# Weighting v with the tokens in the partitions, and summing the residual and the FFN result in PSUM

## The chip, the cores and the metric

One core of a Trainium2 chip runs the whole program. The metric is the device time of one execution in microseconds (us). A profiled execution comes with it: the span is the time from the first to the last instruction that the profile shows. Engine names are those of the profile: PE (matmuls), PEld (their weight loads), DVE (VectorE), ACT (ScalarE), POOL (GpSimd), SP (the engine that issues all DMAs here).

## The reference

An adaptive layer norm block over 8 batches of 512 tokens and 256 features, 16 heads of 16.

```python
sa, ca, ga, sb, cb, gb = six rows of (silu(c) @ wmod), one set for each batch
ga, gb = sign * max(abs, 0.25)
h = layernorm(x) * (1 + ca) + sa
q, k, v = h @ Wq.T + bq, h @ Wk.T + bk, h @ Wv.T + bv
scores = where(mask, q @ k.T, 0) / 4        # mask: j = i, or j = i - 2**n
attn = softmax(scores)                      # over all 512 tokens, zeros included
x = x + ga * ((attn @ v) @ Wo.T + bo)
h = layernorm(x) * (1 + cb) + sb
x = x + gb * (dequant(quant(h)) @ dequant(quant(weight)).T + bias)
```

The mask keeps ten offsets per token: 0, 1, 2, 4, ..., 256. Every other score is 0, so its softmax weight is the same for the whole row. quant is a 6-bit float with one scale per block of 32.

## The kernel before, in words

A batch is one tile of work. Ten offsets (OFFS, numbered n = 0 to 9) take the place of the full attention matrix. q, k and v lie with the features in the partitions (2 halves of 128) and the 512 tokens along the row. For each offset DVE multiplies q by k moved by the offset, simply a shifted slice along the row (qk_product, L1257). PE sums the products over the 16 features of a head (head_sums, L694, L708); ACT copies the sums out, and PE turns them so that the tokens are in the partitions (scores_by_token, L721, L724, into the PSUM pair ps67). DVE and ACT do the softmax there (softmax_max, L1305 on; softmax_weights).

Then the weights go back: ACT and DVE split them in a high and a low part (L1067, L1332), PE turns them into rows (weight_rows), ACT copies the rows (L1070), and PE spreads each over the features with a selection matrix (broadcast, L763, 11 per batch: ten offsets and REST, the weight of all other tokens). DVE multiplies each spread weight by the shifted slice of v (pv_product, L1357); POOL adds the products up in pv_buf (add, L530), where the start is ACT's product of the REST weight and the sum of v (start_acc, L1046). PE projects with the gated Wo (project, L783), DVE adds x from x_res (residual, L1263), giving x1.

The second half: ACT takes sums and squares of x1 and normalises (sums_after, squares_after, norm_after, L947), POOL modulates, DVE finds the block maxima and quantises (block_maxima, quantise), ACT rounds (quantised), DVE scales back (dequantise), PE turns it (xd_transposes, L807), ACT copies (evacuate_xd, L1037), PE multiplies by the gated FFN weight (ffn, L832), and DVE adds x1 (result, L1295) into outb, which SP stores.

Each engine has its own list of instructions in program order and waits on semaphores. The order is written out by hand, a loop of steps b = -3 to 6 and a tail for the last batch. Step b works on batch b (softmax, products), b + 1 (q, v, qk products, scores), b + 2 (h, k), b + 3 (first layer norm: sums_before, squares_before, norm_before), b - 1 (projection, second norm), b - 2 (block maxima, quantise) and b - 3 (FFN, result). All DMAs go through SP in one order: load_x, load_x_res, load_cols, load_row_ga, load_row_gb, load_rows_mod, the biases, store. PSUM is four pairs of banks: ps01 holds q, ps23 is shared by h, k, v, head sums, weight rows, xd and the FFN; ps45 holds the softmax weights and broadcasts; ps67 the scores, broadcasts and the projection.

In DVE's list of a step the products of the two batches alternate, and the copies for other batches lie in between:

```python
qk(0); softmax_low(b); qk(1); residual(b - 1); pv(0); qk(2); pv(1); block_maxima(b - 2); pv(2)
qk(3); pv(3); qk(4); pv(4); qk(5); pv(5); qk(6); pv(6); result(b - 3, 0); qk(7); qk(8); pv(7)
result(b - 3, 1); qk(9); pv(8); pv(9); quantise(b - 2)
```

## Time and profile before

| | us |
|---|---|
| median of 2 runs (lowest, highest) | 424.34 (422.56, 426.11) |
| the profiled execution | 424.12 |
| its span | 422.4 |
| busy: PE, DVE, POOL, ACT | 337.6, 319.8, 256.1, 192.4 |
| mean granted TensorE clock, share of full speed | 0.89 |

The busy times are sums over the span; matmuls overlap one another, so a busy PE is not PE at its peak. A group of instructions is given with its source line, what it writes and reads, how often it ran, its busy time, the mean of one in ns, and the engine's idle time just before, with the engine that ended it.

### The profile page before, as it was taken

What the parts mean: (1) busy time and instruction counts of PE and PEld (TensorE: products, weight loads), DVE (VectorE), ACT (ScalarE), POOL (GpSimd) and SP (SyncE); (2) the same over time, 40 slices, a digit from 0 to 9 for tenths busy, and PEclk for the clock granted to TensorE, in tenths of its full rate; (3) what the DMA queues carried; (4) which work ended last, traced back from release to release, by engine and by line L of the source; (5) the groups of instructions that cost most, each with busy time, mean ns of one, the idle gap of its engine ahead of it and who ended that gap; (6) DMA issues with size and microseconds to landing.
All of it is one profiled execution on the core that took longest, in us unless ns stands there. A gap on an engine that the chain in (4) does not pass through costs nothing. (4 is left out here: it accounts for less than half of the span.)

```text
span 422.4 us, 4379 instructions
## 1 busy us (share of the span) xinstructions
PE 337.6 (80%) x1367; PEld 185.0 (44%) x1367; DVE 319.8 (76%) x362; ACT 192.4 (46%) x501; POOL 256.1 (61%) x172
## 2 busy tenths in 40 slices
PE   4599879968967797679977997799878767759466
PEld 1333344445326433545354446453643344437244
DVE  7319779799873998598899887988696877694761
ACT  1467855318741784277257732553163224511220
POOL 7101519926697659965997598559849862880310
PEclk9789999989996999699999998999695958588886
DMA  7601120101010100020202011201120111002111
GB/s 236 191 0 52 54 64 2 50 0 62 11 41 25 62 29 24 24 78 28 74 18 81 2 50 33 69 2 50 28 73 0 51 38 50 1 23 66 62 51 50
DMA packets 20313, 20.09 MB, mean 48 GB/s; under 512 B 3041, under 2 KB 18738, under 8 KB 20290
## 3 DMA queue, kind: packets, MB, share of 16 engines
q1 hardware_dynamic: 20290, 19.81, 14.6%
q8 instruction: 11, 0.18, 0.2%
q14 instruction: 12, 0.10, 0.1%
HBM read 15.53 MB, written 4.27 MB: 47 GB/s over the span
## 5 line engine op out<-in xcount | busy, mean ns | idle before, releaser
L530 POOL TENSOR_TENSOR pv_buf<-pv_buf 128x1022 f32<-128x1022 f32 (+4 forms) x70 | 158.1, 2258 | 41.6 <-DVE pv_buf L1357 33.6
L1357 DVE TENSOR_TENSOR pv_buf<-ps,vT 128x1024 f32<-128x1024 f32 (+4 forms) x80 | 88.2, 1106 | 20.1 <-PE ps L763 14.3
L1257 DVE TENSOR_TENSOR prod<-ps,kT 128x1024 f32<-128x1024 f32 (+4 forms) x80 | 87.2, 1106 | 17.1 <-PE ps L665 17.1
L763 PE MATMUL ps<-w_rows,sel_bc 128*128 128x512 f32 x176 | 75.8, 516 | 19.4 <-DVE pv_buf L1357 16.3
L783 PE MATMUL ps<-wo_g,pv_buf 128*128 128x256 f32 x144 | 48.0, 507 | 14.0 <-POOL pv_buf L530 14.0
L763 PEld LDWEIGHTS ps<-w_rows,sel_bc 128*128 128x128 f32 x176 | 30.9, 201 | 55.0 <-issue 26.9
L783 PEld LDWEIGHTS ps<-wo_g,pv_buf 128*128 128x128 f32 x144 | 37.2, 264 | 26.0 <-issue 18.4
L832 PE MATMUL ps<-wf_g,xdT 128*128 128x256 f32 x128 | 38.0, 448 | 0.0
L650 PE MATMUL ps<-hT,wT 128*128 128x512 f32 x64 | 33.6, 657 | 3.7 <-ACT hT L1011 3.7
L1070 ACT ACTIVATE w_rows<-ps 128x512 fp32r<-128x512 f32 x24 | 13.5, 596 | 47.0 <-PE ps L739 47.0
L694 PE MATMUL ps<-prod,sel_sum 128*32 128x512 f32 x256 | 32.3, 627 | 0.6 <-DVE prod L1257 0.6
L665 PE MATMUL ps<-hT,wT 128*128 128x512 f32 x64 | 31.7, 618 | 0.0
L513 POOL TENSOR_TENSOR rstd<-var,minus_half 128x4 f32<-128x4 f32 x8 | 9.0, 1130 | 36.7 <-ACT var L995 21.7
L832 PEld LDWEIGHTS ps<-wf_g,xdT 128*128 128x128 f32 x128 | 27.0, 222 | 8.7 <-issue 4.8
L677 PE MATMUL ps<-hT,wT 128*128 128x512 f32 x64 | 30.0, 593 | 0.0
L1263 DVE TENSOR_TENSOR x<-ps,x_res 128x1024 f32<-128x1024 f32 x8 | 9.8, 1223 | 26.0 <-PE ps L783 26.0
L1295 DVE TENSOR_TENSOR outb<-ps,x 128x512 f32<-128x512 f32 x16 | 10.9, 686 | 22.9 <-PE ps L832 22.9
L506 POOL TENSOR_TENSOR rstd<-var,minus_half 128x4 f32<-128x4 f32 x8 | 8.3, 1033 | 31.7 <-ACT var L968 28.7
L947 ACT ACTIVATE x_norm<-x,shift,rstd 128x256 f32<-128x256 f32 x32 | 16.6, 588 | 17.3 <-POOL shift L515 17.3
L1055 ACT ACTIVATE q<-zq,tie 128x1024 fp8e4<-128x1024 f32 x8 | 9.2, 1148 | 32.2 <-DVE zq L1279 19.0
L489 POOL TENSOR_TENSOR wo_g<-wT,row_ga 128x512 f32<-128x512 f32 x8 | 10.2, 1278 | 21.3 <-PE ps L783 16.8
L807 PE MATMUL ps<-ident,zq 128*128 128x128 f32 x64 | 9.6, 298 | 15.7 <-DVE zq L1285 15.7
(141 smaller groups left out, 559.5 us busy)
## 6 DMA issues: line engine op xcount, KB each, us to landing
x_in<-in_L_attn_x SPq DMA_DIRECT2D x8, 512.0 KB, 3.5
x_res<-in_L_attn_x SPq DMA_DIRECT2D x8, 512.0 KB, 4.1
out_x<-outb SPq DMA_DIRECT2D x7, 512.0 KB, 3.0
rows_mod<-mod_rows SPq DMA_DIRECT2D x8, 256.0 KB, 3.1
pv_buf<-in_L_wmod SPq DMA_DIRECT2D x1, 1024.0 KB, 7.6
row_ga<-mod_rows SPq DMA_DIRECT2D x8, 128.0 KB, 3.7
row_gb<-mod_rows SPq DMA_DIRECT2D x8, 128.0 KB, 3.2
pv_buf<-in_L_wmod SPq DMA_DIRECT2D x1, 512.0 KB, 3.9
```

The lines of the kernel that those rows point to most:

```text
L530: nc.gpsimd.tensor_tensor(dst, dst, src[:, :, o:L], ALU.add).then_inc(s_add, 1)
L650: mm = nc.tensor.matmul(ps23[:, j, :], wT[:, 1, k, P * j:P * j + P], hT[:, k, :], start=(k == 0), stop=(k == NC - 1))
L665: mm = nc.tensor.matmul(ps01[:, j, :], wT[:, 0, k, P * j:P * j + P], hT[:, k, :], start=False, stop=(k == NC - 1))
L677: mm = nc.tensor.matmul(ps23[:, j, :], wT[:, 2, k, P * j:P * j + P], hT[:, k, :], start=(k == 0), stop=(k == NC - 1))
L694: mm = nc.tensor.matmul(ps23[32 * g:32 * g + 32, 1, :], sel_sum[:, which, c, :], prod[:, n, c, :], start=(c == 0 and which == 0), stop=(c ...
L763: mm = nc.tensor.matmul(ps[:, c, :], sel_bc[:, s % 4, c, :], w_rows[:, s // 4, :], start=True, stop=True)
L783: mm = nc.tensor.matmul(ps67[:, k2, col:col + D], pv_buf[:, part, k, P * t:P * t + P], wo_g[:, k, :], start=False, stop=last and t % 2 == ...
L832: mm = nc.tensor.matmul(ps23[:, bank, col:col + D], xdT[:, k, P * t:P * t + P], wf_g[:, k, :], start=False, stop=(t % 2 == 1 and k == NC - 1))
L947: ins = nc.scalar.activation(dst[:, t, :], src[:, t, :], ACT.Identity, scale=rstd[:, t:t + 1], bias=shift[:, t:t + 1])
L1070: nc.scalar.activation(w_rows[:, j, :], ps23[:, j % 2, :], ACT.Copy).then_inc(s_wr, 1)
L1257: nc.vector.tensor_tensor(prod[:, n, :, o:L], ps01[:, :, o:L], kT[:, b % 2, :, 0:L - o], ALU.mult).then_inc(s_prod, 1)
L1357: nc.vector.tensor_tensor(dst[:, :, o:L], ps[:, :, o:L], vT[:, b % 2, :, 0:L - o], ALU.mult).then_inc(s_pv, 1)
```

## The change

v is computed with the tokens in the partitions. ACT first takes the mean over the tokens out of h (centre_h), so the product with Wv gives v less its mean over the tokens (v_base); the mean itself is a one-column matmul of the sum of h (v_means), and it carries the weight of all other tokens and the bias of v. The weights then need neither the REST slot nor the way through rows and broadcasts: DVE multiplies the centred v by the weights as they stand, token by token. For the seven offsets from 1 to 64 v must move across partitions: SP copies v_base by DMA into v_shift, one DMA for the rows that stay in their tile of 128 and one for the rows that cross into the next (shift_v). The offsets 128 and 256 are whole tiles and need no copy. POOL sums the products in pv_buf; PE turns the sum (attention_transposes), ACT copies it out and adds the mean of v (evacuate_attention), and the projection follows.

The projection's PSUM sum starts with the bias and, by a matmul with the identity, x_res; ACT copies it out as x1 while it takes the sums (sums_after). So does the FFN with x1 for the first five batches, and ACT copies the result (store_result); the last ones keep DVE's additions. xd_transposes, ffn, v_means and attention_transposes now use ps67. The tail of the last batch is rewritten: DVE and POOL build two partial sums and DVE merges them.

The diff, cut to what the prediction speaks of:

```diff
+    SHIFTED = [n for n in range(NO) if 0 < OFFS[n] < P]
...
+        h_sum = sb("h_sum", [P, 4, NC])
+        h_off = sb("h_off", [P, NC])
+        h_cen = sb("h_cen", [P, NC, L])
+        v_base = sb("v_base", [P, 2, NT, D])
+        v_shift = sb("v_shift", [P, len(SHIFTED), NT, D])
+        v_mean = sb("v_mean", [P, NC])
+        attnT = w_raw[:, 0:2, :, :].rearrange("p a c k -> p (a c k)").rearrange("p (c l) -> p c l", l=L)
...
+            def shift_v(b, n):
+                i, o = SHIFTED.index(n), OFFS[n]
+                sp.wait_ge(s_v, NC * (b + 1))
+                if b > 0:
+                    sp.wait_ge(s_pv, NO * (b - 1) + n + 1)
+                sp.dma_start(v_shift[o:P, i, :, :], v_base[0:P - o, b % 2, :, :]).then_inc(s_shift[i][0], 16)
+                sp.dma_start(v_shift[0:o, i, 1:NT, :], v_base[P - o:P, b % 2, 0:NT - 1, :]).then_inc(s_shift[i][1], 16)
...
             load_cols(2)
+            for n in SHIFTED:
+                shift_v(0, n)
             load_x(3)
...
+            for b in range(LAST):
+                if has(b - 2):
                     load_rows_mod(b - 1)
-                if has(b - 3) and has(b - 2):
+                if has(b - 3):
                     load_row_gb(b - 2)
-                if has(b - 1) and has(b):
+                shift_v(b + 1, 1)
+                shift_v(b + 1, 2)
+                if has(b + 3):
+                    load_cols(b + 3)
+                shift_v(b + 1, 3)
+                if has(b - 1):
                     load_bias_att(b)
                     load_x_res(b)
-                if has(b) and has(b + 1):
-                    load_row_ga(b + 1)
-                if has(b + 3):
-                    load_cols(b + 3)
+                shift_v(b + 1, 4)
+                load_row_ga(b + 1)
+                shift_v(b + 1, 5)
+                shift_v(b + 1, 6)
+                if has(b - 3):
+                    load_bias_ffn(b - 2)
                 if has(b + 4):
                     load_x(b + 4)
-                if has(b - 3) and has(b - 2):
-                    load_bias_ffn(b - 2)
+                shift_v(b + 1, 7)
                 if has(b - 3):
                     store(b - 3)
...
+                t = tiles_of(n)
+                pool.wait_ge(s_pv, NO * b + n + 1)
+                if n > 1:
+                    pool.wait_ge(s_add, NADD * b + n - 1)
+                dst = pv_buf[:, b % 2, t:NT, :]
+                nc.gpsimd.tensor_tensor(dst, dst, ring(b, n)[:, t:NT, :], ALU.add).then_inc(s_add, 1)
...
+            def v_rows(b):
+
+                pe.wait_ge(s_hcen, b + 1)
                 if b == 0:
                     pe.wait_ge(s_wTe, 3)
                     pe.wait_ge(s_k, NC)
                 else:
...
+                    pe.wait_ge(s_s, 2 * b)
+                    pe.wait_ge(s_k, NC * (b + 1))
+                for k2 in (1, 0):
+                    for t in (2 * k2, 2 * k2 + 1):
+                        col = TILE[t][1]
+                        for k in range(NC):
+                            mm = nc.tensor.matmul(ps23[:, k2, col:col + D], h_cen[:, k, P * t:P * t + P],
+                                                  wT[:, 2, k, :], start=(t % 2 == 0 and k == 0),
+                                                  stop=(t % 2 == 1 and k == NC - 1), skip_group_check=True)
+                    mm.then_inc(s_vp, 1)
+
+            def v_means(b):
+
+                pe.wait_ge(s_hT, NC * (b + 1))
+                if b == LAST:
+                    pe.wait_ge(s_x1, LAST)
+                else:
+                    pe.wait_ge(s_d, b + 2)
+                if has(b - 2) and b + 1 < LAST:
+                    pe.wait_ge(s_xdT, b - 1)
+                for c in range(NC):
+                    for k in range(NC):
+                        mm = nc.tensor.matmul(ps67[:, 0, c:c + 1], wT[:, 2, k, P * c:P * c + P],
+                                              h_sum[:, b % 4, k:k + 1], start=(k == 0), stop=(k == NC - 1))
+                mm.then_inc(s_vmp, 1)
+
+            def attention_transposes(b):
+                pe.wait_ge(s_vm, b + 1)
+                if b == LAST:
+                    pe.wait_ge(s_addl, len(LAST_DVE) + 1)
+                else:
+                    pe.wait_ge(s_add, NADD * (b + 1))
+                for t in range(NT):
+                    for c in range(NC):
+                        mm = nc.tensor.transpose(ps67[:, c, P * t:P * t + P], pv_buf[:, b % 2, t, P * c:P * c + P],
+                                                 ident[:, :])
+                mm.then_inc(s_attp, 1)
...
+                pe.wait_ge(s_att, b + 1)
                 for k2 in range(2):
                     nc.tensor.matmul(ps67[:, k2, :].rearrange("p (t c) -> p t c", c=D), ones3[:, 0:P],
                                      bias_att[:, :].unsqueeze(1).broadcast_to([NSPLIT, 2, D]), start=True, stop=False)
...
-            def project_part(part, last):
-
+                if b < LAST:
+                    pe.wait_ge(s_xres, 16 * b + 16)
+                    for k2 in range(2):
+                        nc.tensor.matmul(ps67[:, k2, :].rearrange("p (t c) -> p t c", c=D), ident[:, :],
+                                         x_res[:, 2 * k2:2 * k2 + 2, :], start=False, stop=False)
...
+                ps = ps67 if b < TAIL else ps23
                 if half_ == 0:
                     pe.wait_ge(s_bffn, 16 * b + 16)
                     pe.wait_ge(s_xdT, b + 1)
...
+                    if b < TAIL:
+                        pe.wait_ge(s_x1, b + 3)
                     else:
...
+                        pe.wait_ge(s_s, 2 * B)
                         pe.wait_ge(s_outb, 2 * b)
-                elif b < TAIL:
-                    pe.wait_ge(s_outb, 2 * b + 1)
-                nc.tensor.matmul(ps23[:, bank, :].rearrange("p (t c) -> p t c", c=D), ones3[:, 0:P],
+                nc.tensor.matmul(ps[:, half_, :].rearrange("p (t c) -> p t c", c=D), ones3[:, 0:P],
                                  bias_ffn[:, :].unsqueeze(1).broadcast_to([NSPLIT, 2, D]), start=True, stop=False)
+                if b < TAIL:
+                    nc.tensor.matmul(ps[:, half_, :].rearrange("p (t c) -> p t c", c=D), ident[:, :],
+                                     x1[:, b % NX1, 2 * half_:2 * half_ + 2, :], start=False, stop=False)
...
+                if pre:
+                    v_rows(b + 1)
+                if has(b - 1):
+                    v_means(b - 1)
+                    attention_transposes(b - 1)
+                if ahead:
+                    h_transposes(b + 2, 1)
+                    h_transposes(b + 2, 0)
                 if has(b - 1):
                     project(b - 1)
...
                 if ahead and b != -1:
                     k_rows(b + 2, 1)
...
                     k_rows(b + 2, 0)
                 if b == -1:
                     weight_transposes(3)
...
+                if b == 1:
+                    weight_transposes(4)
                 if pre:
                     head_sums(b + 1, 0)
                 if post:
                     ffn(b - 3, 0)
...
                     ffn(b - 3, 1)
                 if pre:
                     head_sums(b + 1, 1)
...
                     head_sums(b + 1, 2)
...
                     scores_by_token(b + 1)
...
+                act.wait_ge(s_yp, b + 1)
+                for t in range(NT):
+                    ins = nc.scalar.activation(x1[:, b % NX1, t, :], by_token(ps67)[:, t, :], ACT.Identity,
+                                               accum_out=sum2[:, t:t + 1])
+                ins.then_inc(s_x1, 1)
...
+            def store_result(b):
+                if b > 0:
+                    act.wait_ge(s_out, 16 * b)
+                for half_ in range(2):
+                    act.wait_ge(s_ffp, 2 * b + half_ + 1)
+                    nc.scalar.activation(outb[:, 2 * half_:2 * half_ + 2, :],
+                                         ps67[:, half_, :].rearrange("p (t c) -> p t c", c=D),
+                                         ACT.Copy).then_inc(s_outb, 1)
...
+            def centre_h(b):
+
+                act.wait_ge(s_hT, NC * (b + 1))
+                if b > 0:
+                    act.wait_ge(s_vp, NC * b)
+                    act.wait_ge(s_hcen, b)
+                nc.scalar.activation(h_off[:, :], h_sum[:, b % 4, :], ACT.Copy, scale=-1.0 / L).then_inc(s_hoff, 1)
+                act.wait_ge(s_hoff, b + 1)
+                for c in range(NC):
+                    ins = nc.scalar.activation(h_cen[:, c, :], hT[:, c, :], ACT.Identity, bias=h_off[:, c:c + 1])
+                ins.then_inc(s_hcen, 1)
...
+            def evacuate_attention(b):
+                act.wait_ge(s_vmp, b + 1)
+                if b > 0:
+                    act.wait_ge(s_att, b)
+                for c in range(NC):
+                    ins = nc.scalar.activation(v_mean[:, c:c + 1], ps67[:, 0, c:c + 1], ACT.Identity, scale=1.0 / L,
+                                               bias=bias_cols[:, NC + c:NC + c + 1])
+                ins.then_inc(s_vm, 1)
+                act.wait_ge(s_vm, b + 1)
+                act.wait_ge(s_attp, b + 1)
+                if b > 0:
+                    act.wait_ge(s_yp, b)
+                for c in range(NC):
+                    ins = nc.scalar.activation(attnT[:, c, :], ps67[:, c, :], ACT.Identity, bias=v_mean[:, c:c + 1])
+                ins.then_inc(s_att, 1)
...
+                    evacuate_v(b + 1)
                 if norm1:
                     squares_before(b + 3)
-                if main:
-                    evacuate_v(b + 1)
-                    start_acc(b)
+                if has(b - 1):
+                    evacuate_attention(b - 1)
                 if ahead:
                     h_modulated(b + 2, 1)
                     h_modulated(b + 2, 0)
+                    evacuate_k(b + 2, 1)
+                    evacuate_k(b + 2, 0)
+                    centre_h(b + 2)
                 if has(b - 1):
                     sums_after(b - 1)
-                if ahead:
-                    evacuate_k(b + 2, 1)
-                    evacuate_k(b + 2, 0)
+                if b == 1:
+                    evacuate_weight(4)
                 if has(b - 1):
                     squares_after(b - 1)
                 if norm1:
                     norm_before(b + 3)
-                if has(b - 1):
-                    norm_after(b - 1)
+                if has(b - 3):
+                    store_result(b - 3)
 
                 act.wait_ge(s_sp, 2 * (b + 1) + 1)
                 if b >= 0:
...
                 nc.scalar.activation(s2_sb[:, :], ps23[:, 0, :], ACT.Copy).then_inc(s_s, 1)
                 if b == -1:
                     norm_before(2)
+                if has(b - 1):
+                    norm_after(b - 1)
...
+                if n in SHIFTED:
+                    i = SHIFTED.index(n)
+                    if b == 0:
+                        dve.wait_ge(s_const, CONST_ALL)
+                    dve.wait_ge(s_shift[i][0], 16 * b + 16)
+                    dve.wait_ge(s_shift[i][1], 16 * b + 16)
+                    v_n = v_shift[:, i, :, :]
+                else:
+                    v_n = v_base[:, b % 2, 0:NT - t, :]
+                weights = w[:, t:NT, SLOT[n], :].unsqueeze(3).broadcast_to([P, NT - t, HEADS, DH])
+                nc.vector.tensor_tensor(dst[:, t:NT, :].rearrange("p t (h e) -> p t h e", e=DH),
+                                        v_n.rearrange("p t (h e) -> p t h e", e=DH), weights,
                                         ALU.mult).then_inc(s_pv, 1)
...
+                pv(0)
                 qk(0)
-                if main:
-                    softmax_low(b)
                 qk(1)
-                if has(b - 1):
-                    residual(b - 1)
-                pv(0)
+                pv(1)
                 qk(2)
-                pv(1)
+                pv(2)
                 if has(b - 2):
                     block_maxima(b - 2)
-                pv(2)
                 qk(3)
                 pv(3)
                 qk(4)
...
                 pv(5)
                 qk(6)
                 pv(6)
-                if has(b - 3):
-                    result(b - 3, 0)
                 qk(7)
                 qk(8)
+                qk(9)
                 pv(7)
-                if has(b - 3):
-                    result(b - 3, 1)
-                qk(9)
                 pv(8)
                 pv(9)
```

## Rows read from the trace of the kernel before

**Rows 1.** The page, part 1: busy us (share of the span) and instructions of each engine.

```profile
PE 337.6 (80%) x1367; PEld 185.0 (44%) x1367; DVE 319.8 (76%) x362; ACT 192.4 (46%) x501; POOL 256.1 (61%) x172
```

**Rows 2.** One line's instructions, softmax_max: ns min/median/max, first and last start.

```profile
L1305 DVE TENSOR_REDUCE ps<-ps x8: 886/886/900, 47.1 to 336.8; 128x64 f32<-128x704 f32 x8
```

**Rows 3.** Windows, step 4 and a tail stretch: PE, PEld, DVE, ACT, POOL busy, clock, DMA, GB/s.

```profile
208.60:249.60 41.00, 35.88 (x165) 19.88 (x164) 36.17 (x40) 24.17 (x66) 32.68 (x19) 1.00 0.12 39
...
344.30:350.60 6.30, 6.30 (x19) 5.04 (x19) 1.75 (x2) 1.09 (x2) 0.57 (x1) 0.58 0.19 64
```

**Rows 4.** Groups by line, whole kernel, DVE and POOL.

```profile
L530 POOL TENSOR_TENSOR pv_buf<-pv_buf 128x1022 f32<-128x1022 f32 (+4 forms) x70 | 158.1, 2258 | 41.6 <-DVE pv_buf L1357 33.6 <-POOL pv_buf L530 5.0
L1357 DVE TENSOR_TENSOR pv_buf<-ps,vT 128x1024 f32<-128x1024 f32 (+4 forms) x80 | 88.2, 1106 | 20.1 <-PE ps L763 14.3 <-POOL pv_buf L530 5.8
...
L1295 DVE TENSOR_TENSOR outb<-ps,x 128x512 f32<-128x512 f32 x16 | 10.9, 686 | 22.9 <-PE ps L832 22.9
...
L1263 DVE TENSOR_TENSOR x<-ps,x_res 128x1024 f32<-128x1024 f32 x8 | 9.8, 1223 | 26.0 <-PE ps L783 26.0
...
L1332 DVE TENSOR_TENSOR w_split<-ps,w_split 128x768 fp32r<-128x768 f32 x8 | 7.6, 947 | 0.9 <-ACT w_split L1067 0.9
```

**Rows 5.** Timeline of PE in step 4: start, us, line, what, [idle before].

```profile
209.23 1.98 PE L665 MATMUL ps<-hT,wT 128*128 128x512 f32 x4
211.84 1.09 PE L807 MATMUL ps<-ident,zq 128*128 128x128 f32 x8 [0.62 <-DVE zq L1285]
...
215.04 3.69 PE L783 MATMUL ps<-wo_g,pv_buf 128*128 128x256 f32 x16 [1.58 <-POOL pv_buf L530]
...
221.40 1.88 PE L677 MATMUL ps<-hT,wT 128*128 128x512 f32 x4
...
240.04 1.99 PE L832 MATMUL ps<-wf_g,xdT 128*128 128x256 f32 x8
241.96 1.93 PE L694 MATMUL ps<-prod,sel_sum 128*32 128x512 f32 x16
...
244.48 1.07 PE L708 MATMUL ps<-prod,sel_sum 128*32 128x512 f32 x8
...
246.76 1.00 PE L724 MATMUL ps<-fold,s_sb 128*128 128x64 f32 x8
```

**Rows 6.** Groups by line, whole kernel, ACT.

```profile
L947 ACT ACTIVATE x_norm<-x_in,shift,rstd 128x256 f32<-128x256 f32 x32 | 16.5, 587 | 10.1 <-POOL shift L508 9.9
...
L964 ACT ACTIVATE dump<-x_in,negmean 128x256 f32<-128x256 f32 x28 | 13.9, 497 | 0.2
...
L1011 ACT ACTIVATE hT<-ps,cols 128x512 f32<-128x512 f32 x16 | 12.2, 781 | 5.5 <-PE ps L638 5.4
...
L955 ACT ACTIVATE dump<-x_in 128x256 f32<-128x256 f32 x28 | 11.2, 401 | 0.3 <-DMA x_in<-in_L_attn_x 0.3
...
L1037 ACT ACTIVATE xdT<-ps 128x512 f32<-128x512 f32 x16 | 8.6, 591 | 18.9 <-PE ps L807 18.9
```

**Rows 7.** DMA: page part 3, the packets of 10 to 11 us, and a load.

```profile
q1 hardware_dynamic: 20290, 19.81, 14.6%
...
DMA packets 104, 0.43 MB, mean 426 GB/s; under 512 B 0, under 2 KB 0, under 8 KB 104
...
x_in<-in_L_attn_x SPq DMA_DIRECT2D x8, 512.0 KB, 3.5
```

**Rows 8.** Timeline of SP's queue, 28 to 100 us: start, us to issue, line.

```profile
39.88 0.34 SPq L334 DMA_DIRECT2D cols<-mod_cols  x1
...
51.77 0.33 SPq L349 DMA_DIRECT2D row_ga<-mod_rows  x1
```

**Rows 9.** Timelines of PE and DVE in the tail, 325 to 423 us.

```profile
344.35 6.29 PE L783 MATMUL ps<-wo_g,pv_buf 128*128 128x256 f32 x16
...
352.61 2.35 DVE L1357 TENSOR_TENSOR pv_buf<-ps,vT 128x1024 f32<-128x1024 f32 x2 [0.70 <-PE ps L763]
...
391.50 1.22 DVE L1263 TENSOR_TENSOR x<-ps,x_res 128x1024 f32<-128x1024 f32 x1 [6.25 <-PE ps L783]
```

425 lines of the change are left out of this document (130 added, 295 removed).

## The prediction

> **What bounds the kernel now.** I read the page's busy shares first [rows 1]. No engine is full over the span, so the shares alone name no bound. The starts of the score reduction (softmax_max, once per batch) cut the span into stages [rows 2]: 47.1 us of head, seven steps in 289.7 us (41.4 each), and 85.6 us from the last start to the end of the 422.4 us span. The profiled execution took 424.12 us, so 1.7 us lie around the span; its time is within 0.1% of the median of the runs, 424.34. The busy times of one of the quick steps [rows 3], with PE's clock granted in full (1.00), show VectorE (DVE) at 36.2 of 41.0 us and TensorE (PE) at 35.9. The groups by line say for whom [rows 4]: the residual waited 26.0 us in all for the projection, the result adds 22.9 us for the FFN, the weighted products 14.3 us for the broadcast matmuls. So DVE leads a step, and PE work in front of it stretches it. The timeline of one step on PE and the groups of ScalarE (ACT) [rows 5, 6] give the prices below.
>
> **DVE and GpSimd (POOL).** DVE loses the residual (1.22 us) and two result adds (2 x 0.69) in a step, the subtraction of the high part (0.95) and one small product: together some 3.7 us. It gains whole tiles: eight products of 1024 elements, one of 768 and one of 512, about 11.4 us against 11.0 (88.2/8). Each product still has one operand in SBUF and one in PSUM, as now, so I keep 1.2 us for a full one; the inner broadcast of the weights from PSUM is not shown; its price lies between 1.1 (today's mean) and, an assumption, double that, 2.2, and up to 2.0 each would hide in the 8 us below. So 36.2 becomes about 33 us. POOL drops the merge and adds whole tiles: nine adds of at most 2.26 to 2.4 for ten, about 20.5 for 22.6, so 32.7 [rows 3] becomes 30.6. Neither can then bound a step of 41 us, and DVE would save 8 us per step if its scores came in time. They do not, for the following reason.
>
> **PE and ACT as one chain.** PE loses 22 broadcast matmuls and 12 transposes per step. It gains eight transposes (1.1, as for the quantised tile), four one-column matmuls for the mean of v (1.0, the price of the four folding ones, which also load 128 columns each), and four identity matmuls of 512 columns in fp32: a pair of those is 1.88 us in the v rows, so 0.9 each. ACT loses five copies and the weighted start, and gains the centring of h (two passes of 512, at 0.69 to 0.78), two copies of the attention, two of the result, and small instructions. What matters is the order. PSUM pair ps67 now serves, in series within one step: scores, transposed xd, mean of v, attention, projection, FFN, and scores again. Each fp32 matmul stands twice in the trace. From the end of scores_by_token(b) = 0, in a full step (b = 3, 4), all at the full clock [rows 5, 6]:
> PE q_rows to 4.5 (twice 1.98 and the biases, 0.3 each); xd_transposes to 5.5; v_rows, eight matmuls of 256 priced like the projection (3.69), to 9.2; v_means to 10.2. ACT copies v at 9.9, then does squares_before (13.9/7 and two small ones, 2.5) to 12.4 and the mean to 12.8. Only now attention_transposes, to 13.9, the copy to attnT, 15.2, and project: bias 0.6, identity 1.8, 3.7, to 21.4. k_rows follow in PE's order, twice 1.88, to 25.1; ACT copies k to 25.9, centres h to 27.5, and only then runs sums_after to 29.2 (four at 0.40), which is now the copy that frees ps67. ffn(b-3) waits for that: two halves of 0.3 + 0.9 + 2.0, to 35.7. Head sums 1 and 2 are queued behind ffn: 1.93 and 1.07, to 38.7; the copy 0.6, scores_by_token 1.5, hand-overs 0.1: 41.0. A full step is 41 us, as the fast steps are now. The added wait is that of ffn on x1(b-1); behind it stand the head sums, for them waits ACT's score copy, and for that DVE. Step 2 has no ffn: 36.5 (after sums_after, ACT's squares_after, 2.5, norm_before, 2.1, and the score copies end last). Step 5 has no squares_before: 38.6. Step 6 has no k rows and no centring: 33.5, DVE's own length. Steps 2 to 6 sum to 190.6 us.
>
> **Head and tail.** Two centrings, sums of h and one copy less put ACT 2.4 us later: first scores at 49.5. Step 0 then takes 28.5 (DVE's products and PE's scores, no quantising) and step 1 36.8 (five more us of DVE for the FFN weight, no block maxima): third scores at 114.8. In the tail the products start after the weights, without the projection in front: before, the first was at 352.61, 15.8 after the last scores, with a projection of 6.29 ahead of it at a granted clock of 0.58 [rows 3, 9]; now at 6.7. The merge and the attention's transposes, copy and whole projection come after the products, and ffn(5) stands ahead of them in PE's queue. I get the last residual 44 to 52 us after the scores instead of 54.7 (391.50), and take 7 us saved: a tail of 78.6.
>
> **The shifts.** Fourteen DMAs per batch copy about 3.5 MB from SBUF to SBUF. No row shows such a copy, nor one of 127 rows. The nearest rows: 512 KB over 128 partitions lands in 3.5 us, and while only rows of 4 KB moved, the 16 engines together did 426 GB/s, 26.6 per engine; over the kernel 19.81 MB took 14.6% of 16 engines' span, 20.1 GB/s per engine [rows 7]. Lengths of 128, 112, 96 and 64 rows split into 16 equal shares. 127 is prime: in equal shares it is one share of 127, that is 520 KB in 19.6 us at 26.6 GB/s, against 3.5 if it is spread. 126 gives 14 shares, 124 four (4.8 us). I take equal shares, which is the choice on which most hangs; bounds 3.5 and 25.9 us (20.1 GB/s). The Trainium skill says the same of such a transfer (DMA: Bandwidth & Descriptors, Why a DMA increments its semaphore by 16 and not by 1): a copy runs on the largest number of engines up to 16 that divides the row counts, and on 127 rows that is one. By that rule the sum is the one below; without it, it is the first rival's; no run here shows it yet.
> Where does it bite? Everything on SP's queue has a share on that one engine and goes behind: x_in(b+4) lands 35.1 us after the first shift is issued (29.8 of shift shares at 26.6 GB/s, 3.0 for its share of the two x loads, 2.3 of gate row and landing, an estimate). In a full step the issue is at 11.4 (product 1 done), the landing at 46.5, 5.5 into the next step; sums_before may start as late as 6.0 before ACT's copy of v moves. So steps hide it, by 0.5 us. The first two do not. The seven shifts of batch 0 stand on SP between load_cols(2) (39.88 before) and load_x(3) and ahead of the spill of the rows (row_ga at 51.77) [rows 8]. The engine is busy from 40.7 to 71.4, x_in(3) lands at 74 instead of 55.7 (norm_before(2), which frees the buffer, comes some 4 us later than now, and the load takes 3.5), and ACT, in order, holds evacuate_v(1), h and k behind sums_before(3): second scores at 91.7 instead of 78.0. The spill ends at 75.5, so SP reaches shift_v(1, 1) at 80.2, x_in(4) lands at 113.2, and the third scores come 30.6 later, at 143.8 instead of 114.8. Steps 2 and 3 lose 1.5 and 1.3 more. Last scores: 143.8 + 190.6 + 2.8 = 337.2, against 336.8 now. With 78.6 and 1.7: 417.5, say 418.
>
> **Rivals.** One: the 127 rows are spread, or the late x is no hindrance: 114.8 + 190.6 + 78.6 + 1.7 = 386. For it: the other DMAs of 128 rows are fast. Two, on the slower side: the single engine moves SBUF to SBUF nearer 20.1 GB/s. The 29.8 us become 39.4, and x lands 44.7 after the issue. From 37.1 on (41 less 3.9, the way from x over v to the next issue), that is below 24.9 GB/s, the loop x, v, shift, x sets the step, here at 48.6 us. Third scores at 165, last at 387: 467. For it is only the mean over small packets. Three: PE's clock falls while ffn and the attention wait; a projection was 6.29 us at a clock of 0.58, most of the stretch at the lower of the two levels, against 3.69 at 1.00 [rows 3, 5, 9], and with ffn and k rows a step gains 5 us: 418 + 25 = 443. Against it: the waits on PE are under 3 us each, as now. Four: only part of the late x is lost, the gain in steps remains: 396 to 406.
>
> **How the numbers follow.** Forecast 0.55 (its own range 406 to 432: the tail's bounds, 3 to 10 us, and one or two us per step), rival one 0.20, two 0.09, three 0.08, four 0.08. The range, 384 to 438, leaves out rival two and half of rival one. 2% (8.5 us) is about what a measurement of this kernel tells from no change: below 416 lie rivals one and four and a quarter of the forecast's case, 0.42; within it 0.42; above 433 rivals two, three at the most: 0.16.
>
> **What would show it.** Right: the DMA issues give the 127-row copy about 20 us to landing and the others of a step far less; the first ACT sums on x_in(3) and x_in(4) wait for DMA by 15 to 20 us; the DVE busy time of a step near 33; the FFN matmuls wait for ACT's x1, and DVE for the score matmuls, by several us per step; the last score reduction starts near 337. Wrong: a 127-row copy landing in 4 us, or steps well under 38 us with DVE near full (the chain is then mis-laid), or DVE products above 1.3 us, or GpSimd's adds stretched beyond 2.4 us.

## The result: 445.8 us, slower by 5%

The changed kernel takes 445.78 us (median of 11 runs, 444.15 to 447.29), the kernel before 425.0 us in the same call (10 runs, 422.0 to 426.14): a ratio of 1.050, with a 95% interval of 1.047 to 1.053. The forecast was 418, the range 384 to 438. The profiled execution took 445.03 us and its span is 443.3, so 1.7 us lie around it, as before. Where some executions of a kernel were over 1.5% slower than its fastest, the medians below count them and the ratios don't.

The page of the changed kernel, parts 1 and 3, answers to [rows 1, 7]:

```profile
PE 312.1 (70%) x1315; PEld 182.9 (41%) x1315; DVE 298.8 (67%) x332; ACT 186.2 (42%) x508; POOL 237.0 (53%) x168
...
q1 hardware_dynamic: 28858, 48.13, 36.7%
```

Every compute engine does less than before, DVE by 21 us, POOL by 19, PE by some 25, and the kernel is 21 us longer: it waits more. The DMA queue's packets take two and a half times the share. The windows between the starts of the score reduction (answers to [rows 2, 3]; columns: stretch, length, busy PE, PEld, DVE, ACT, POOL, granted clock, DMA share, GB/s) show where:

```profile
43.23:95.72 52.49, 26.25 (x103) 12.61 (x102) 26.95 (x29) 14.93 (x40) 20.17 (x13) 0.71 0.37 101
95.72:154.27 58.55, 32.15 (x137) 18.49 (x136) 30.51 (x34) 20.98 (x64) 24.83 (x16) 0.74 0.42 119
154.27:194.44 40.17, 28.55 (x133) 17.80 (x132) 32.27 (x32) 21.99 (x65) 28.90 (x17) 0.85 0.37 109
194.44:245.35 50.91, 41.05 (x163) 23.74 (x162) 34.88 (x34) 22.89 (x68) 31.20 (x18) 0.81 0.42 124
245.35:290.01 44.66, 37.41 (x163) 22.01 (x162) 34.13 (x33) 23.98 (x69) 29.98 (x17) 0.89 0.41 122
290.01:327.03 37.02, 33.25 (x163) 19.81 (x162) 32.23 (x34) 18.52 (x47) 28.13 (x14) 1.00 0.28 90
327.03:362.25 35.22, 32.16 (x146) 18.57 (x145) 32.94 (x34) 14.31 (x38) 27.12 (x14) 0.90 0.43 128
362.25:443.30 81.05, 50.41 (x176) 35.12 (x176) 51.51 (x62) 21.08 (x49) 35.05 (x19) 0.70 0.28 86
```

The last two steps, which load no x_in, are quick (37.0 and 35.2 us). The first five load one, and no engine is busy for more than 84% of any of them: in the first two DVE is busy for half of 52.5 and 58.6 us. The view of waits names the releaser. Its rows on DMA (us in total, times, longest):

```profile
ACT dump L896 <- DMA x_in<-in_L_attn_x: 73.3, 5, 27.9
DVE pv_buf L1322 <- DMA v_shift<-v_base: 16.4, 5, 8.3
```

ACT's timeline at the first four of the waits for x_in (start, us, line, what, idle before):

```profile
76.86 0.42 ACT L896 ACTIVATE dump<-x_in 128x256 f32<-128x256 f32 x1 [27.94 <-DMA x_in<-in_L_attn_x]
120.81 0.42 ACT L896 ACTIVATE dump<-x_in 128x256 f32<-128x256 f32 x1 [22.22 <-DMA x_in<-in_L_attn_x]
164.18 0.42 ACT L896 ACTIVATE dump<-x_in 128x256 f32<-128x256 f32 x1 [7.03 <-DMA x_in<-in_L_attn_x]
208.36 0.42 ACT L896 ACTIVATE dump<-x_in 128x256 f32<-128x256 f32 x1 [11.03 <-DMA x_in<-in_L_attn_x]
```

Before, ACT waited 0.3 us in all for x_in [rows 6]. Now it stands 73.3 us with all its later work behind it. SP's queue (start, us that the issue takes) answers to [rows 8]; L358 is a shift's copy inside a tile, L359 the one across tiles that follows it, L318 the load of x_in, L381 the spill of the rows, L337 a load that waits for that spill:

```profile
34.63 0.75 SPq L358 DMA_DIRECT2D v_shift<-v_base  x1
35.42 8.13 SPq L359 DMA_DIRECT2D v_shift<-v_base  x1
...
60.41 0.59 SPq L318 DMA_DIRECT2D x_in<-in_L_attn_x  x1
61.05 0.57 SPq L381 DMA_DIRECT2D mod_rows<-x  x1
77.04 0.35 SPq L337 DMA_DIRECT2D row_ga<-mod_rows  x1
...
81.47 0.71 SPq L358 DMA_DIRECT2D v_shift<-v_base  x1
82.22 8.52 SPq L359 DMA_DIRECT2D v_shift<-v_base  x1
...
107.31 1.51 SPq L318 DMA_DIRECT2D x_in<-in_L_attn_x  x1
```

The first shift of a batch is issued at 34.63, 81.47, 123.50, 166.87 and 212.02, and the sums over x_in start 39.3 to 42.2 us later, in all five steps alike (the fifth at 253.30). From there the next shift follows in 2.7 to 4.6 us. That is a loop, x to v to shift to x, of 42 to 47 us, and it sets the steps: from the third start of the score reduction to the sixth they average 45.2 us, the loop's last three rounds 44.7. What happens inside it, by the packets moved in three windows (38 to 42, 106 to 110 and 116 to 120 us):

```profile
DMA packets 24, 0.10 MB, mean 25 GB/s; under 512 B 0, under 2 KB 0, under 8 KB 24
...
DMA packets 384, 1.00 MB, mean 251 GB/s; under 512 B 76, under 2 KB 145, under 8 KB 384
...
DMA packets 57, 0.10 MB, mean 25 GB/s; under 512 B 7, under 2 KB 40, under 8 KB 57
```

At both ends of the loop one engine works alone, at 25 GB/s (the DMA share there is 0.06 and 0.07, one engine of 16); in the middle all move, at 251 GB/s where the loads of before did 426 [rows 7].

### The profile page after: what moved, and what is told of

It is laid out like the page before. It is cut to its first block and busy times, and to the rows that moved or that the text cites. A ratio compares the mean times of both kernels' runs of the same rounds, so it can differ in the third digit from the quotient of the medians.

```text
span 443.3 us, 4342 instructions
## 1 busy us (share of the span) xinstructions
PE 312.1 (70%) x1315; PEld 182.9 (41%) x1315; DVE 298.8 (67%) x332; ACT 186.2 (42%) x508; POOL 237.0 (53%) x168
## 5 line engine op out<-in xcount | busy, mean ns | idle before, releaser
L520 POOL TENSOR_TENSOR pv_buf<-pv_buf 128x1024 f32<-128x1024 f32 (+2 forms) x63 | 137.9, 2189 | 65.8 <-DVE pv_buf L1322 60.7
L1322 DVE TENSOR_TENSOR pv_buf<-v_shift,ps 128x1024 f32<-128x1024 f32 x56 | 67.7, 1211 | 24.9 <-DMA v_shift<-v_base 16.4
L896 ACT ACTIVATE dump<-x_in 128x256 f32<-128x256 f32 x28 | 11.3, 402 | 73.3 <-DMA x_in<-in_L_attn_x 73.3
L811 PE MATMUL ps<-wf_g,w_raw 128*128 128x256 f32 x128 | 37.7, 446 | 2.2 <-POOL wf_g L494 2.2
L641 PE MATMUL ps<-hT,wT 128*128 128x512 f32 x64 | 32.4, 654 | 3.8 <-ACT hT L963 3.8
L657 PE MATMUL ps<-hT,wT 128*128 128x512 f32 x64 | 33.8, 653 | 0.0
L811 PEld LDWEIGHTS ps<-wf_g,w_raw 128*128 128x128 f32 x128 | 28.0, 226 | 12.9 <-issue 6.3
L773 PE MATMUL ps<-wo_g,w_raw 128*128 128x256 f32 x128 | 30.7, 395 | 0.0
L773 PEld LDWEIGHTS ps<-wo_g,w_raw 128*128 128x128 f32 x128 | 26.2, 205 | 9.8 <-issue 6.5
L674 PE MATMUL ps<-wT,h_cen 128*128 128x256 f32 x128 | 29.0, 380 | 0.0
L485 POOL TENSOR_TENSOR wo_g<-wT,row_ga 128x512 f32<-128x512 f32 x8 | 10.2, 1272 | 30.3 <-PE ps L773 30.3
L674 PEld LDWEIGHTS ps<-wT,h_cen 128*128 128x128 f32 x128 | 23.9, 190 | 5.2 <-issue 2.3
L702 PEld LDWEIGHTS ps<-ident,pv_buf 128*128 128x128 f32 x64 | 10.5, 192 | 35.2 <-ACT v_mean L999 35.1
L767 PE MATMUL ps<-x_res,ident 128*128 128x512 f32 x28 | 22.8, 961 | 0.6 <-DMA x_res<-in_L_attn_x 0.6
## 6 DMA issues: line engine op xcount, KB each, us to landing
x_in<-in_L_attn_x SPq DMA_DIRECT2D x8, 512.0 KB, 11.2
```

Source lines behind the costliest of these rows:

```text
L520: nc.gpsimd.tensor_tensor(dst, dst, ring(b, n)[:, t:NT, :], ALU.add).then_inc(s_add, 1)
L641: mm = nc.tensor.matmul(ps23[:, j, :], wT[:, 1, k, P * j:P * j + P], hT[:, k, :], start=(k == 0), stop=(k == NC - 1))
L657: mm = nc.tensor.matmul(ps01[:, j, :], wT[:, 0, k, P * j:P * j + P], hT[:, k, :], start=False, stop=(k == NC - 1))
L674: mm = nc.tensor.matmul(ps23[:, k2, col:col + D], h_cen[:, k, P * t:P * t + P], wT[:, 2, k, :], start=(t % 2 == 0 and k == 0), stop=(t % 2 ...
L702: mm = nc.tensor.transpose(ps67[:, c, P * t:P * t + P], pv_buf[:, b % 2, t, P * c:P * c + P], ident[:, :])
L767: nc.tensor.matmul(ps67[:, k2, :].rearrange("p (t c) -> p t c", c=D), ident[:, :], x_res[:, 2 * k2:2 * k2 + 2, :], start=False, stop=False)
```

## Experiments

Each edit is against the changed kernel where nothing else is said. Line numbers move with the edits.

**The shares of the copies.** 112 rows first, then the rest:

```diff
-sp.dma_start(v_shift[o:P, i, :, :], v_base[0:P - o, b % 2, :, :]).then_inc(s_shift[i][0], 16)
+cut = {1: 112, 4: 112}.get(o, 0)
+if cut:
+    sp.dma_start(v_shift[o:o + cut, i, :, :], v_base[0:cut, b % 2, :, :]).then_inc(s_shift[i][0], 16)
+sp.dma_start(v_shift[o + cut:P, i, :, :], v_base[cut:P - o, b % 2, :, :]).then_inc(s_shift[i][0], 16)
...
-dve.wait_ge(s_shift[i][0], 16 * b + 16)
+dve.wait_ge(s_shift[i][0], 16 * pieces * (b + 1))
```

> Only the shifts by 1 and by 4 change: their copies of 127 and 124 partitions are each sent as 112 rows and the rest (15 and 12 rows); nothing else. Theory A (one engine): the 127-row copy runs on one DMA engine (in the changed kernel's trace 24 packets of 4 KB in 4 us, 25 GB/s, between 38 and 42 us), and what is queued behind it, x_in above all, lands late; ScalarE waits 73.2 us in five steps for x_in and the rest of the step follows. Then those waits fall under 20 us in all, no shift's issue takes over 3 us of SP, the first scores of the third batch start near 120 us instead of 154, full steps take 37 to 41 us, and the whole 390 (384 to 402). Theory B (the chain over the two PSUM banks sets the step, the wait for x_in only lies beside it): steps stay at 41 to 51 us and the time at 430 to 446. Theory C (the bytes themselves: 3.5 MB of copies per batch, at the 223 to 234 GB/s that the trace shows from 54 to 62 us, are 15 us of all engines, whatever the spread): x_in still lands over 10 us after its issue, and the time is 420 to 440.

Measured: 389.5 us, 0.915 of before (0.909 to 0.922); the profiled execution took 386.8. Some of its windows (first two steps, a full one, the sixth):

```profile
42.85:74.28 31.43, 26.45 (x103) 12.29 (x102) 26.43 (x28) 15.05 (x40) 20.00 (x14) 0.84 0.72 198
74.28:110.03 35.75, 27.95 (x137) 16.09 (x136) 30.43 (x34) 20.89 (x64) 24.62 (x16) 0.95 0.54 146
...
146.21:190.75 44.54, 39.25 (x163) 22.08 (x162) 33.61 (x34) 23.15 (x68) 32.27 (x19) 0.86 0.45 120
...
232.54:269.56 37.02, 33.25 (x163) 19.81 (x162) 32.23 (x33) 18.52 (x47) 28.14 (x14) 1.00 0.52 140
```

And its wait for x_in, from the view of waits:

```profile
ACT dump L901 <- DMA x_in<-in_L_attn_x: 8.8, 2, 5.8
```

The bytes are the same, and 56 us are gone: 43.9 of the 58.2 us of span in the first two steps, 13.2 in the next three. Theory A holds, though the full steps took 44.5 and 41.8 us where 37 to 41 were expected. B falls; C falls too, since x_in now lands 4.8 us after its issue at the median instead of 11.2. Only the shift by 1 split, the 124 rows left on four shares:

```diff
+cut = {1: 112}.get(o, 0)
```

> As the first, but only the shift by 1 is split (112 and 15 rows); the 124-row copy of the shift by 4 stays as it is. Theory A with the 127-row copy alone to blame: within 3 us of the run with both split. If the 124-row copy (SP held 5.5 us at the issue behind it) counts too: 396 to 410, between the two. Theories B and C: as the changed kernel, 430 to 446.

Measured: 401.6 us (0.944, 0.940 to 0.948). So, split in this order, the 127 rows cost 44 us and the 124 rows 12. And the dose raised, 113 of the 126 rows on one engine as well:

```diff
+cut = {2: 113}.get(o, 0)
```

> The changed kernel, with the shift by 2 made worse: its copy of 126 rows is sent as 113 rows and 13 rows. Same bytes; by theory A 113 rows go to the same single engine as the 127, so that it has 240 packets of 4 KB per batch instead of 127 (at 160 ns each 38 us instead of 20). Theory A: x_in lands some 18 us later in the steps that load one, five of them, and the time rises by 60 to 100 us, to 505 to 545. Theories B and C (same bytes, same chain): 444 to 456.

Measured: 575.6 us (1.353, 1.348 to 1.359), 30 us beyond the upper end. The row of its waits (in all, times, longest):

```profile
ACT dump L901 <- DMA x_in<-in_L_attn_x: 154.4, 5, 44.0
```

Its first shifts are issued at 34.70, 97.68, 157.80 and 218.21, and the sums over x_in start 57.4 to 58.3 us later each time: the same loop, 17 us longer. I had counted only the five steps that load an x_in; those grew by 83 us, as expected. The sixth grows as well, from 37.0 to 47.5 us (373.09 to 420.55), the seventh by 13.6 and the tail by 22.8, and DVE waits 89.4 us in all for v_shift.

**Is there a threshold?** Half the dose, 61 rows on one engine:

```diff
+cut = {1: 66}.get(o, 0)
```

> The changed kernel with the shift by 1 cut into 66 rows and 61 rows: 61 is prime too, so one engine has 61 packets of 4 KB of it per batch (9.8 us at 160 ns) instead of 127. With 0 such rows the kernel took 401.6 us, with 127 it took 445.8, with 240 it took 575.6. Theory D (a loop with a threshold: x_in lands a fixed time after the first shift is issued, and sets the step only where that time is beyond about 37 us; it was 39 to 42 us with 127 rows, so it would be near 32 with 61): steps fall back to those of the run without, only the first two steps keep some of the loss, 402 to 412 in all. Theory E (every row on the one engine costs the same, with nothing to hide it): on the straight line from 401.6 to 445.8, 420 to 426.

Measured: 416.6 us (0.981, 0.973 to 0.988; four times between 412.1 and 419.7), between the two. The windows of its steps 3 to 5:

```profile
174.50:218.75 44.25, 39.00 (x163) 22.07 (x162) 34.79 (x34) 22.89 (x68) 31.22 (x18) 0.87 0.48 133
218.75:260.43 41.68, 36.39 (x163) 22.22 (x162) 32.24 (x34) 24.32 (x69) 31.07 (x17) 0.92 0.48 135
260.43:297.45 37.02, 33.25 (x163) 19.81 (x162) 32.23 (x34) 18.52 (x47) 28.14 (x14) 1.00 0.41 116
```

And the same of the kernel without such rows (only the shift by 1 split):

```profile
159.66:204.31 44.65, 39.36 (x163) 22.12 (x162) 33.59 (x33) 23.11 (x68) 32.25 (x19) 0.86 0.52 136
204.31:246.11 41.80, 36.51 (x163) 22.05 (x162) 32.25 (x34) 24.37 (x69) 31.01 (x17) 0.92 0.49 134
246.11:283.13 37.02, 33.25 (x163) 19.82 (x162) 32.23 (x34) 18.51 (x47) 28.14 (x14) 1.00 0.48 118
```

They are equal to 0.4 us, although x_in lands 31.6 to 35.1 us after the first shift and ACT still waits for it. So the full steps do have the threshold of theory D, between 35 and 39 us; its total was too low, because the first two steps lose 9.4 and 3.3 us to those without, and the third 1.8. The 127 rows alone, with nothing behind them:

```diff
-for n in SHIFTED:
-    shift_v(0, n)
+shift_v(0, 1)
...
-shift_v(b + 1, 2)
...
-if n in SHIFTED:
+if n == 1:
     i = SHIFTED.index(n)
```

> The changed kernel with the shift by 1 alone, its 127 rows on one engine as in the change; the products of the shifts by 2 to 64 read the unshifted v and their twelve DMAs are left out, so the output is not the reference's. Without any shift DMA the kernel took 387.8 us, without the 127 rows on one engine 401.6, with all 445.8. Theory D (the copy of 20 us alone is hidden in a step; only with the shares of the other shifts behind it on the same engine does x_in land beyond 37 us): from the third step on as without shifts, and some 5 and 10 us lost in the first two, 396 to 407. Theory E (each of the 127 rows on one engine costs, whatever stands behind them): near 387.8 + 44 = 432, 425 to 438.

Measured: 401.9 us (0.948, 0.942 to 0.954), as theory D had it: 14 us over the kernel without any shift DMA. One copy of 20 us is no harm in a full step (44.7 and 41.8 us, as without any); with the other shifts behind it on the same engine it is. The kernel without any, all fourteen DMAs left out and the products reading the unshifted v:

```diff
-            def shift_v(b, n):
...
-                    v_n = v_shift[:, i, :, :]
+                    v_n = v_base[:, b % 2, :, :]
```

> The changed kernel without its fourteen shift DMAs: every product of the shifts by 1 to 64 reads the unshifted v instead (same size, same instructions on the engines), so the output is not the reference's. It says what the shifts still cost once they are spread (389.5 us). If spread shifts lie beside other work altogether: 384 to 392. If their volume still costs (SP busy 0.6 to 1.4 us at each of the issues, 235 GB/s in all, x_in landing 4.8 us after its issue at the median instead of 3.5, and ScalarE waiting 8.8 us for it): 372 to 383.

Measured: 387.8 us (0.916, 0.911 to 0.920). The spread shifts cost 1.7 us of 389.5, which is within the spread of the runs: they lie beside other work.

**The queue or the engine?** x_in issued by ScalarE, its loads taken out of SP's list:

```diff
 norm(x_in, x_norm, rstd1, shift1, s_xnorm)
+if has(b + 1):
+    act.wait_ge(s_xnorm, b + 1)
+    nc.scalar.dma_start(x_in[:, :, :], x[b + 1].rearrange("(t p) c -> p t c", p=P)).then_inc(s_xin, 16)
```

> The changed kernel, with the loads of x_in issued from ScalarE's queue, right after the layer norm that frees the tile, instead of from SP's queue between the shifts; the shifts stay as they are. If the harm lies in the order of SP's queue (SP held 8 us at one issue, x_in issued late and put behind the 127-row copy's packets): x_in is issued up to 17 us earlier, lands within 6 us, ScalarE's waits for it fall under 15 us, and the time comes to 400 to 415. If it lies in the shared engine, whatever queue feeds it: x_in still lands 10 to 20 us after its issue, and the time stays at 430 to 446. Theory B: 430 to 446 with the waits gone.

Measured: 427.2 us (1.004, 1.001 to 1.007), between the two cases. x_in still takes 11.2 us to land, but is issued earlier (at 47.08 instead of 60.41 in the head), and ACT's waits for it fall to 22.8 us. Others take its place:

```profile
DVE pv_buf L1316 <- DMA v_shift<-v_base: 34.9, 11, 10.5
```

So taking x_in out of SP's queue was worth 19 us; the other 38 down to the spread kernel went only with the shares on the loaded engine.

**The copies alone.** Added to the kernel before, after its last store:

```diff
+h2_rows = h2[:, :, :].rearrange("p t c -> p (t c)")
+for i, (to, rows) in enumerate(((0, 128), (1, 112), (1, 127), (4, 124), (0, 128))):
+    sp.dma_start(zq[to:to + rows, :], h2_rows[0:rows, :]).then_inc(s_alone, 16)
+    sp.wait_ge(s_alone, 16 * (i + 1))
```

> The kernel before, unchanged, with five copies from SBUF to SBUF added on SP's queue after its last store, rows of 4 KB, each waited for before the next: 128 rows in place, 112 rows shifted by one partition, 127 rows shifted by one, 124 rows shifted by four, and the 128 again. Nothing else moves at that time, so each copy's price is seen alone. The prediction's terms: 127 rows in one share 19.6 us at 26.6 GB/s, 124 rows in four shares 4.8 us, 112 and 128 rows in 16 shares 1.1 and 1.3 us of transfer, each plus about 2 us around it (from 0.5 MB landing in 3.5 us, an estimate). If copies from SBUF to SBUF on all 16 engines go at the 234 to 251 GB/s that the traces of the changed and the spread kernel show while several of them are queued, then 112 and 128 rows take 1.9 and 2.2 us of transfer instead, and the rate belongs to such copies; if they go at 426 GB/s alone, it belongs to the crowd. The span grows by 35 to 45 us.

Measured: 468.7 us (one time), 43 more than the kernel before beside it. The packets inside the first four copies (windows 425.6 to 426.8, 428.6 to 430.2, 433 to 453 and 455 to 462 us):

```profile
DMA packets 122, 0.50 MB, mean 416 GB/s; under 512 B 0, under 2 KB 0, under 8 KB 122
...
DMA packets 109, 0.43 MB, mean 266 GB/s; under 512 B 5, under 2 KB 5, under 8 KB 109
...
DMA packets 122, 0.50 MB, mean 25 GB/s; under 512 B 0, under 2 KB 0, under 8 KB 122
...
DMA packets 112, 0.45 MB, mean 64 GB/s; under 512 B 2, under 2 KB 2, under 8 KB 112
```

128 rows in place go at 416 GB/s (the fifth copy, the same again, as fast), 112 rows shifted by one at 266, the 127 rows at 25 for 20 to 21 us, the 124 at 64 in this window and for some 8 us in all. The DMA share in the last three windows is 0.96, 0.06 and 0.23, that is 16, one and four engines. The low rate is thus not the crowd's: it is there with one copy alone, about 16 GB/s for each engine where several shift rows, against 25 for one. That the shift makes it, and not that 112 rows are fewer than 128, is likely but not shown: no copy of 112 rows in place was run.

**The other half of the change.** On the kernel with both splits, the sums back on DVE:

```diff
-nc.tensor.matmul(ps67[:, k2, :].rearrange("p (t c) -> p t c", c=D), ident[:, :],
-                 x_res[:, 2 * k2:2 * k2 + 2, :], start=False, stop=False)
...
 pv(5)
+if has(b - 1):
+    residual(b - 1)
...
 qk(9)
+if has(b - 3):
+    result(b - 3, 0)
```

> The spread kernel (both splits), with the other half of the change undone: no identity matmuls; VectorE adds the residual (between the products 5 and 6) and the FFN result (around product 7) from PSUM, ScalarE only sums x1 as before and copies no result. Per full step PE loses 4 x 0.9 us, ScalarE 1.2, VectorE gains 1.22 + 2 x 0.69 = 2.6 and stands in order for the projection and the FFN. If moving the sums off VectorE is part of what makes 389.5: 398 to 412. If a step is set by the chain over the PSUM pair, so that the identity matmuls cost what the adds saved: 382 to 394.

Measured: 381.9 us (0.900, 0.893 to 0.906), 8 less than with the sums in PSUM; the intervals do not overlap. Moving both sums to PE and ACT is a loss in this kernel, where ACT copies x1 late. Next, on the same base, ACT's copy of x1 ahead of k and the centring:

```diff
+if has(b - 1):
+    sums_after(b - 1)
 if ahead:
     evacuate_k(b + 2, 1)
     evacuate_k(b + 2, 0)
     centre_h(b + 2)
-if has(b - 1):
-    sums_after(b - 1)
```

> The spread kernel, with ScalarE's copy of x1 (which frees the PSUM pair for the FFN) ahead of the two copies of k and the centring of h instead of behind them. The prediction's chain has the projection done at 21.4 us of a step, the x1 copy ending at 29.2 behind k and the centring, and the FFN waiting for it. If that chain sets the full steps (44.5 and 41.8 us in the spread kernel): the FFN starts some 2 to 4 us earlier in four steps, 376 to 384. If VectorE or GpSimd sets them: 387 to 393.

Measured: 379.4 us, four times between 370.9 and 381.1; all of them lie below the four of the spread kernel (386.8 to 391.8). On this kernel, with both splits and the early copy, two more edits, each by itself. Only the FFN's sum back on DVE:

```diff
-nc.tensor.matmul(ps[:, half_, :].rearrange("p (t c) -> p t c", c=D), ident[:, :],
-                 x1[:, b % NX1, 2 * half_:2 * half_ + 2, :], start=False, stop=False)
...
+result(b - 3, 0)
```

> The kernel with both splits and the early x1 copy (379.4 us median, one run of 370.9), with the FFN's residual alone back on VectorE: no identity matmul for x1, no copy of the result by ScalarE, two adds of 0.69 us around product 7 instead. Four steps have an FFN. If the chain over the PSUM pair still sets them, each gets up to 2 us shorter by the two identity matmuls (0.95 each at the full clock), less where VectorE is already full (32.6 of 33.5 us in the last one): 366 to 376. If VectorE's 1.4 us more, in order behind the FFN, count: 378 to 386.

Measured: 373.8 us (0.882, 0.877 to 0.887). The times (370.7 to 382.5) overlap those of the kernel with the early copy, so what this edit adds to it is not shown by them. Its two full steps, which took 44.5 and 41.8 us in the spread kernel:

```profile
147.27:185.35 38.08, 34.72 (x159) 21.09 (x158) 34.03 (x36) 22.29 (x66) 32.02 (x18) 0.91 0.51 141
185.35:222.82 37.47, 33.27 (x159) 20.50 (x158) 35.70 (x36) 23.19 (x67) 30.28 (x18) 0.95 0.52 149
```

PE in the first of them, in the spread kernel (above) and here (below): the start of the FFN and of the head sums behind it.

```profile
179.53 0.37 PE L807 MATMUL ps<-bias_ffn,ones 3*128 3x512 bf16 x1 [1.93 <-ACT x L926]
185.72 1.92 PE L724 MATMUL ps<-prod,sel_sum 128*32 128x512 f32 x16
...
175.83 0.38 PE L807 MATMUL ps<-bias_ffn,ones 3*128 3x512 bf16 x1
180.31 1.92 PE L724 MATMUL ps<-prod,sel_sum 128*32 128x512 f32 x16
```

The FFN takes 6.2 us with its identity matmuls and 4.5 without, and the wait of 1.93 us for ACT's x1 is gone. So both lay on the chain that ends in the scores. Whether the attention's sum in PSUM still costs anything once ACT copies early, no run says. And on the kernel with the early copy, the copies of 126 and 120 rows split as well:

```diff
+cut = {1: 112, 2: 112, 4: 112, 8: 112}.get(o, 0)
```

> The kernel with both splits and the early x1 copy, with the copies of 126 and 120 rows split too (112 rows and 14 or 8), so that all shifts' first pieces are 112 rows or fewer in shares of 16. If 14 and 15 shares are as good as 16: as the kernel without these two splits, 370 to 381, two more DMAs on SP per batch costing nothing. If the two engines left out, or the two more issues (0.6 to 1.4 us of SP each), matter: 3 to 6 us to either side of it.

Measured: 375.8 us (0.880, 0.872 to 0.888), six times between 369.8 and 381.4, which can't be told from the kernel with the early copy alone: no difference between 14 or 15 shares and 16 is seen. With either of these two edits the change is 12% faster than the kernel before.

## Why the prediction was wrong

**What held.** DVE's busy time is 32.2 to 34.9 us in the last five steps (forecast 33), POOL's 27 to 31 (30.6). The groups that answer to [rows 4]:

```profile
L520 POOL TENSOR_TENSOR pv_buf<-pv_buf 128x1024 f32<-128x1024 f32 (+2 forms) x63 | 137.9, 2189 | 65.8 <-DVE pv_buf L1322 60.7
...
L1322 DVE TENSOR_TENSOR pv_buf<-v_shift,ps 128x1024 f32<-128x1024 f32 x56 | 67.7, 1211 | 24.9 <-DMA v_shift<-v_base 16.4 <-POOL pv_buf L520 8.4
```

A product with the broadcast weights costs 1.21 us (taken at 1.2, bounds 1.1 and 2.2). The chain over ps67 runs in the order laid out: the sixth step is 37.0 us (38.6), with the added wait where it was put, though it is 1.9 us and not the several that I named as a sign. PE's timeline there, answering to [rows 5]:

```profile
304.98 3.62 PE L773 MATMUL ps<-wo_g,w_raw 128*128 128x256 f32 x16
...
315.81 0.37 PE L802 MATMUL ps<-bias_ffn,ones 3*128 3x512 bf16 x1 [1.93 <-ACT x L921]
```

The projection ends 18.6 us into the step (18.9 by the forecast's chain less its squares), the FFN waits for ACT's x1. That this chain could be shortened was not weighed: the kernels with the early copy and with sums on DVE show it. Two other signs missed: ACT waits 27.9 and 22.2 us for the first two late x_in (15 to 20), and the last score reduction starts at 362.3 us (near 337).

**The unhindered sum held as a whole.** Rival one, the same terms without the late x, gave 386; the spread kernel took 389.5 us, its profiled execution 386.8. That closeness is luck in part, as inside misses cancel: the head is 42.9 us and not 49.5 (it became 4 us shorter than before [rows 2], not 2.4 longer); the first two steps 31.4 and 35.8 (28.5, 36.8); the full steps 44.5 and 41.8 (41), at a granted clock of 0.86 and 0.92 where I took the full one (in the first of them the q rows and the identity pair of the projection take 10.1 us, in the sixth step, at 1.00, 5.9); the tail 82.4 (78.6). The changed kernel's own tail is 81.1; two rows of DVE in it answer to [rows 9]:

```profile
369.25 1.22 DVE L1322 TENSOR_TENSOR pv_buf<-v_base,ps 128x1024 f32<-128x1024 f32 x1
...
412.34 1.23 DVE L1225 TENSOR_TENSOR x<-ps,x_res 128x1024 f32<-128x1024 f32 x1 [4.61 <-PE ps L773]
```

The first product starts 7.0 us after the last scores (6.7), the last residual 50.1 (44 to 52). So the tail saved 4.5 us, not 7.

**Equal shares held.** 127 rows moved on one engine, 20 us at 25 GB/s. The Trainium skill (DMA: Bandwidth & Descriptors, Why a DMA increments its semaphore by 16 and not by 1) says that such a copy runs on the largest number of engines up to 16 that divides the row counts; the runs agree, as rates (25, 64, 266 GB/s on 127, 124 and 112 rows), as DMA shares of one, four and 16 engines, and as times (445.8, 401.6 and 389.5 us with one and four shares taken away in turn).

**The step that failed** is "x_in(b+4) lands 35.1 us after the first shift is issued (29.8 of shift shares at 26.6 GB/s ...)", and with it "So steps hide it, by 0.5 us". Measured are 39.3 to 42.2 us. The term that was mis-sized is the 29.8. The 127 rows in it were priced nearly right, 19.6 us against 20 to 21 at 25 to 26 GB/s. The other shares on that engine, 10.2 us at 26.6 GB/s, were not: if they go at the 266 GB/s of the lone shifted copy, 16.6 for one engine, they take 16.3. That makes 35.1 + 6.1 + about 1 = 42, an estimate at the upper end of what was measured, since the trace gives no rate for this engine by itself while others move. At 25 GB/s throughout the sum would be 37.0, already the point where the loop begins to bind. The rate came from a load out of HBM [rows 7], and the bounds that I carried (26.6 and 20.1) didn't reach down to it. The Trainium skill (SBUF — State Buffer, Summary: rules for kernel authors) has transfers inside SBUF estimated at 436 GB/s; the copy in place, at 416, agrees, the shifted one, at 266, does not, and the measurement decides.

Forecast and measurement by stage: head 49.5 and 43.2; steps 42.2 and 52.5, 52.1 and 58.6, 38.0 and 40.2, 42.3 and 50.9, 41.0 and 44.7, 38.6 and 37.0, 33.5 and 35.2; tail 78.6 and 81.1. The differences sum to 27.6 us, and 417.5 + 27.6 is the profiled 445. By the spread kernel the late x costs 43.9 us in the first two steps, where I had 29, and 13.2 in the next three, where I had 2.8.

**The rivals.** What came is rival two's mechanism, the loop, from the point that I had named: beyond 37.1 us it sets the step, and 61 rows (35.1 at most) against 127 rows (39.3 at least) bracket that. It came at a price between the forecast's and its own (44.7), less for the rate of one engine alone, which stayed at 25, than (by the estimate above) for the rate when several shift rows. I gave it 0.09, because I judged its two halves, one engine and all, by one number. Rival three, the clock, came in part: it lengthened the spread kernel's full steps, as said. In the changed kernel it is there as a follower: PE idles behind ACT in the first two steps and is granted 0.71 and 0.74, against 0.84 and 0.95 in the spread kernel. How much of the 43.9 us that is was not measured by itself.

## What to carry to other kernels

Before a copy is added, look at its row count: 127 partitions, a prime number, were one DMA engine's work, and whatever shared that engine was late with it; cutting it into a multiple of sixteen and a rest took 56 us off here, for two more issues per batch. Price a transfer by a row of its own kind (from where to where, and whether it changes the partition), and compare the landing with the loop that it closes, not only with the wait in front of it. When an engine is relieved, ask which chain its work joins: the sums, put back on DVE, took 8 us off.

## What was not expected of the hardware

- The DMA that SP issues right behind a copy of 127 rows holds SP for 7.8 to 8.5 us (in one step it is the second one behind; 11.5 for the last batch), the one behind 124 rows for 4.5 to 5.6 (0.3 for the small loads in [rows 8]); with 113 more rows on that engine an issue takes 16.4 to 17.6; in the spread kernel the shifts' issues in the head take 0.6 to 1.4. So a narrow copy delays its queue at the issue too.
- A copy from SBUF to SBUF that moves rows by one partition runs at 266 GB/s on all engines (112 rows), one in place at 416 (128 rows), each with nothing else moving. Four shares shifted by four partitions run at 64 GB/s, 16 per engine, and a single share at 25, each copied once. Why, no run here settles.
